# One fold matmul and denominators over equal rows for each chunk's sums, queries packed by tile on ScalarE, and other unit places in the last chunk but one

### Which function is being tuned?

```python
x = x + _L0_conv_ref(_gn(x), ...)
# second block, on _gn(x), b = 2, c = 32, n = 2304
q = _conv1x1(x, Wq, bq).reshape(b, c, n)
k = _conv1x1(x, Wk, bk).reshape(b, c, n)
v = _conv1x1(x, Wv, bv).reshape(b, c, n)
scores = jnp.einsum('bci,bcj->bij', q, k)
attn = jax.nn.softmax(scores, axis=-1)
out = jnp.einsum('bcj,bij->bci', v, attn)
x = x + out
```

### What does the change do?

Of the sums in bank 7, the denominators (32 equal rows) now go to the rows of the chunk's image, and the three groups of value sums to the other rows. One float32 matmul with a 128x32 selector folds the three groups; VectorE inverts the 32 equal rows of denominators over all 384 queries, multiplies and adds. ScalarE copies a chunk's queries into `qu`, one 128-column block for each tile, two chunks ahead, and the units load these instead of every third column of `qst`. In chunk 10 the units of chunk 11 run at steps 0 to 2 and its `max_parts` at step 3. The last weighted sums wait for one step's exponential sums at a time. In the lead the three `g_piece` calls come ahead of the three `g_piece_low`, and step 37 of the first block takes the other order of its three TensorE calls.

```diff
+LAST_UNITS_AT, LAST_PARTS_AT = [4, 4, 2, 0, 0, 0], 3
...
-COPY_AT, TOQ_AT, BACK_AT = 9, 3, 4
+COPY_AT, PACK_AT, FOLD_AT, BACK_AT = 9, 8, 3, 4
...
-                if step <= NT:
+                if step <= NT + 1:
                     fold_tile(step)
...
+                queries = qu[:, n % 2, t] if n else qst[b][0:96, CH * c + t:CH * (c + 1) + t - 2:IT]
+                mm(ps[:, unit_bank(k), 0:MAXU[u][1]], queries, kst[b][0:96, MAXU[u][0]:MAXU[u][0] + MAXU[u][1]],
                    start=True, stop=True).then_inc(S["a_mm"], 1)
...
+            def fold_groups(n):
+                b = n // NCH
                 pe.wait_ge(S["o_copied"], n + 1)
                 if n:
                     pe.wait_ge(S["o_done"], n)
                 projected(first_slot(n + 1) if n < 4 else second_slot(min(n, 8)))
-                for t in range(IT):
-                    last = mm(ps[:, 2, CH + (C + 1) * t:CH + (C + 1) * (t + 1)], fin[:, P * t:P * t + P], wt("selo"),
-                              start=True, stop=True)
-                last.then_inc(S["ot_mm"], 1)
-            def sums_back(n):
-                for t in range(IT):
-                    last = mm(ps[C * b:C * b + C, 2, P * t:P * t + P], onorm[:, t], wt("ident"), start=True, stop=True)
-                last.then_inc(S["o_back"], 1)
+                mm(ps[C * b:C * b + C, 2, 0:CH], wt("fold")[:, C * b:C * b + C], fin[:], start=True, stop=True)\
+                    .then_inc(S["o_back"], 1)
...
+                    if k == NK - 2:
+                        summed(k + h + 1)
+                    for f, g in enumerate(value_groups(b)):
+                        mm(ps[32 * g:32 * g + 32, 7, 0:CH], vst[n // NCH][:, GROUP * (s + h) + f],
                            ex[:, (GROUP * (k + h) + f) % EX], start=(s + h == 0), stop=(s + h == STEPS - 1))
-                    last = mm(ps[96:128, 7, 0:CH], wt("ones")[:, 0:C], es[:, (k + h) % ES], start=(s + h == 0),
+                    last = mm(ps[C * b:C * b + C, 7, 0:CH], wt("ones")[:, 0:C], es[:, (k + h) % ES], start=(s + h == 0),
                               stop=(s + h == STEPS - 1))
...
-                    if s == TOQ_AT and n >= 1:
-                        sums_to_queries(n - 1)
-                    if s == BACK_AT and n >= 1:
-                        sums_back(n - 1)
+                    if s == FOLD_AT and n >= 1:
+                        fold_groups(n - 1)
...
+            def pack_queries(n):
+                b, c = divmod(n, NCH)
+                if n >= 3:
+                    act.wait_ge(S["a_mm"], UNITS * (n - 1))
+                act.wait_ge(S["rest_done"], PROJ.index((b, 1, c)) - LOW_ON_DVE + 1)
+                nc.scalar.copy(qu[:, n % 2], qst[b][0:96, CH * c:CH * (c + 1)].rearrange("r (i t) -> r t i", t=IT))\
+                    .then_inc(S["q_packed"], 1)
...
             low_part(9)
+            pack_queries(1)
...
+                    if j == PACK_AT and n + 2 < NCH * B:
+                        pack_queries(n + 2)
...
-            g_piece(0)
-            g_piece(1)
-            g_piece_low(0)
-            g_piece(2)
-            g_piece_low(1)
-            g_piece_low(2)
+            for f in range(3):
+                g_piece(f)
+            for f in range(3):
+                g_piece_low(f)
...
-            def means(n):
-                own(V.reciprocal(rz2, o[:, :, C]))
-                own.wait()
-                V.tensor_tensor(onorm[:], o[:, :, 0:C], rz2.rearrange("p (t o) -> p t o", o=1).to_broadcast([P, IT, C]),
-                                ALU.mult).then_inc(S["ot_norm"], 1)
+            def denominators(n):
+                b = n // NCH
+                dve.wait_ge(S["o_copied"], n + 1)
+                V.reciprocal(rden[C * b:C * b + C], fin[C * b:C * b + C]).then_inc(S["o_den"], 1)
...
-                V.tensor_tensor(res[r, n % 2], ps[r, 2, 0:CH], x1[r, CH * c:CH * c + CH], ALU.add).then_inc(S["o_done"], 1)
+                dve.wait_ge(S["o_den"], n + 1)
+                own(V.tensor_tensor(rden[r], ps[r, 2, 0:CH], rden[r], ALU.mult))
+                own.wait()
+                V.tensor_tensor(res[r, n % 2], rden[r], x1[r, CH * c:CH * c + CH], ALU.add).then_inc(S["o_done"], 1)
...
-                    if p == PARTS_AT and n + 1 < NCH * B:
+                    if p == (LAST_PARTS_AT if n == NCH * B - 2 else PARTS_AT) and n + 1 < NCH * B:
                         max_parts(n + 1)
...
-                    if p == TOQ_AT and n >= 1:
-                        means(n - 1)
+                    if p == FOLD_AT and n >= 1:
+                        denominators(n - 1)
                     if p == BACK_AT and n >= 1:
                         finish(n - 1)
```

More of the change, by code:

```diff
@@ L90 @@
 _at = 0
-for _name, _n in [("ident", P), ("wall", P), ("sel", C), ("selo", C + 1), ("ones", SR), ("b1", 1),
+for _name, _n in [("ident", P), ("wall", P), ("sel", C), ("fold", 2 * C), ("ones", SR), ("b1", 1),
                   ("b2", 1), ("ba", 1), ("bd", 1), ("bq", 1), ("bk", 1), ("bv", 1), ("a1", 1), ("a2", 1), ("aa", 1),
@@ L213, in build @@
         fin = put("fin", [P, CH], F32, o); o += 4 * CH
-        onorm = put("onorm", [P, IT, C], F32, o); o += 4 * IT * C
+        rden = put("rden", [B * C, CH], F32, o_r)
         res = put("res", [B * C, 2, CH], F32, o); o += 8 * CH
         assert o <= o_r
+        qu = put("qu", [3 * C, 2, IT, P], F32R, o_r + 4 * CH)
         ps = ctx.enter_context(nc.psum_tensor("ps", [P, 8, 512], F32))
@@ L246, in build @@
         mhl = small[:, 160:172].rearrange("p (k j t) -> p k j t", k=2, t=IT)
-        rz2 = small[:, 186:189]
         bd6 = small[0:B * C, 184:185]
@@ L257, in build @@
             "tr_mm", "tr_copied", "col_part", "col_sum", "pv_mm", "pv_copied", "fin_mm", "x1_ready",
-            "gn1_ready", "rstd1_ready", "g1_ready", "g1_high", "g1_low", "xbv_ready", "proj_mm", "proj_hi", "proj_rest", "proj_done", "rest_done",
+            "gn1_ready", "rstd1_ready", "g1_ready", "g1_high", "g1_low", "xbv_ready", "proj_mm", "proj_hi", "proj_rest", "proj_done", "rest_done", "q_packed",
             "v_mm", "v_copied", "a_mm", "a_max", "m_parts", "m_row", "s_mm", "s_exp", "ex_sum", "ex_sum_dve", "o_mm", "o_copied",
-            "ot_mm", "ot_norm", "o_back", "o_done", "out_done0", "out_done1", "dve", "pool"]}
+            "o_den", "o_back", "o_done", "out_done0", "out_done1", "dve", "pool"]}
         block = ctx.enter_context(nc.Block())
@@ L732, in max_scores @@
                     projected(CHUNK_NEEDS[n])
+                    pe.wait_ge(S["q_packed"], n)
                 if k == THIRD_BANK_FROM:
@@ L736, in max_scores @@
                     pe.wait_ge(S["a_max"], last_unit_in_bank(k) + 1)
-                mm(ps[:, unit_bank(k), 0:MAXU[u][1]], qst[b][0:96, CH * c + t:CH * (c + 1) + t - 2:IT], kst[b][0:96, MAXU[u][0]:MAXU[u][0] + MAXU[u][1]],
+                queries = qu[:, n % 2, t] if n else qst[b][0:96, CH * c + t:CH * (c + 1) + t - 2:IT]
+                mm(ps[:, unit_bank(k), 0:MAXU[u][1]], queries, kst[b][0:96, MAXU[u][0]:MAXU[u][0] + MAXU[u][1]],
                    start=True, stop=True).then_inc(S["a_mm"], 1)
-            def sums_to_queries(n):
+            def fold_groups(n):
+                b = n // NCH
                 pe.wait_ge(S["o_copied"], n + 1)
@@ L745, in sums_to_queries @@
                 projected(first_slot(n + 1) if n < 4 else second_slot(min(n, 8)))
-                for t in range(IT):
-                    last = mm(ps[:, 2, CH + (C + 1) * t:CH + (C + 1) * (t + 1)], fin[:, P * t:P * t + P], wt("selo"),
-                              start=True, stop=True)
-                last.then_inc(S["ot_mm"], 1)
-            def sums_back(n):
-                b = n // NCH
-                pe.wait_ge(S["ot_norm"], n + 1)
-                for t in range(IT):
-                    last = mm(ps[C * b:C * b + C, 2, P * t:P * t + P], onorm[:, t], wt("ident"), start=True, stop=True)
-                last.then_inc(S["o_back"], 1)
+                mm(ps[C * b:C * b + C, 2, 0:CH], wt("fold")[:, C * b:C * b + C], fin[:], start=True, stop=True)\
+                    .then_inc(S["o_back"], 1)
             def scores(n, j):
@@ L771, in scores, with summed @@
                    start=True, stop=True).then_inc(S["s_mm"], 1)
+            def summed(steps):
+                pe.wait_ge(S["s_exp"], GROUP * steps)
+                on_dve = sum(sum_on_dve(i) for i in range(steps))
+                if on_dve:
+                    pe.wait_ge(S["ex_sum_dve"], on_dve)
+                pe.wait_ge(S["ex_sum"], steps - on_dve)
             def weighted_sums(k):
                 n, s = divmod(k, STEPS)
[L776 to L780, removed]
+                if k < NK - 2:
+                    summed(k + 2)
                 if k == 0:
@@ L784, in weighted_sums @@
                     pe.wait_ge(S["o_copied"], n)
+                b = n // NCH
                 for h in range(2):
-                    for f in range(GROUP):
-                        mm(ps[32 * f:32 * f + 32, 7, 0:CH], vst[n // NCH][:, GROUP * (s + h) + f],
```

(20 more changed lines are left out.)

### What did one profiled run look like?

The page is one execution under the profiler, slowest core; times in us unless marked ns, Lnnn a source line. Parts: engine busy times, 40 slices in busy tenths (PEclk is TensorE's granted clock), DMA queues, the critical chain, the costliest instruction groups (busy, mean ns, idle before and its releaser), DMA issues.

```text
span 405.7 us, 7142 instructions
## 1 busy us (share of the span) xinstructions
PE 366.8 (90%) x2414; PEld 279.2 (69%) x2414; DVE 300.2 (74%) x542; ACT 262.7 (65%) x603; POOL 250.5 (62%) x245
## 2 busy tenths in 40 slices
PE   3799997789899999879879999999999999999895
PEld 3687976789897888867447956666566666666542
DVE  4659358988888888879888677677678677768622
ACT  2564657689887788957265466766765665555561
POOL 4153374766667466662320388778778878888951
PEclk9699999999999999989999599999999999999999
DMA  5002510361010000000000000000000000000000
GB/s 145 0 2 31 87 51 0 86 83 43 11 35 19 25 27 25 29 0 2 2 0 0 0 3 2 7 7 0 6 6 7 0 8 6 2 6 7 7 1 10
DMA packets 6899, 7.97 MB, mean 20 GB/s; under 512 B 4240, under 2 KB 4880, under 8 KB 6704
## 3 DMA queue, kind: packets, MB, share of 16 engines
q1 hardware_dynamic: 6720, 7.39, 9.0%
q10 hardware_dynamic: 144, 0.14, 0.1%
HBM read 1.47 MB, written 0.59 MB: 5 GB/s over the span
## 4 chain that ended last, share of the span: by engine, by line
PE 60%; DVE 15%; ACT 9%; POOL 7%; issue 5%; DMA 2%; SPq 0%; DVEq 0%; ACTq 0%; POOLq 0%
PE ps L737 13%; PE ps L787 12%; PE ps L770 8%; PE ps L624 5%; PE ps L653 4%; PE ps L606 4%; POOL rsum L446 4%; POOL prob L421 3%; ACT yt L981 3%; DVE yb L1211 2%; PE ps L747 2%; DVE small L1250 2%; PE ps L756 2%; PE ps L589 2%; PE ps L705 2%
## 5 line engine op out<-in xcount | busy, mean ns | idle before, releaser
L1316 DVE TENSOR_REDUCE small<-ps 128x1 f32<-128x512 f32 (+1 forms) x180 | 107.3, 633 | 39.2 <-PE ps L737 36.7
L1052 ACT ACTIVATE ex<-ps 128x384 f32<-128x384 f32 x216 | 91.1, 492 | 58.2 <-PE ps L770 58.2
L466 POOL TENSOR_TENSOR es<-ex 128x384 f32<-128x384 f32 x69 | 69.5, 1007 | 42.7 <-PE ps L789 23.5
L469 POOL TENSOR_TENSOR es<-es,ex 128x384 f32<-128x384 f32 x69 | 69.5, 1007 | 5.4
L446 POOL TENSOR_TENSOR rsum<-rsum,prob 128x576 f32<-128x576 f32 x36 | 50.7, 1407 | 35.6 <-DVE rsum L1240 35.6
L737 PE MATMUL ps<-kst,qst 96*128 96x512 f32 (+1 forms) x180 | 70.0, 449 | 2.0 <-DVE qst L1309 1.2
L737 PEld LDWEIGHTS ps<-kst,qst 96*128 96x128 f32 x180 | 43.7, 256 | 25.2 <-DVE small L1316 21.2
L770 PE MATMUL ps<-qst,kst 98*128 98x384 f32 x216 | 54.9, 358 | 1.8 <-DMA qst<-small 1.6
L787 PE MATMUL ps<-ex,vst 128*32 128x384 f32 x432 | 53.7, 492 | 0.8 <-issue 0.8
L789 PE MATMUL ps<-es,wts 128*32 128x384 f32 x144 | 53.2, 492 | 0.0
L606 PE MATMUL ps<-yb,gt 120*128 120x120 f32 (+2 forms) x360 | 48.7, 283 | 3.7 <-ACT gt L907 1.4
(11 more groups left out here) (145 smaller groups left out, 585.2 us busy)
## 6 DMA issues: line engine op xcount, KB each, us to landing
prob<-prob SPq DMA_DIRECT2D x12, 252.0 KB, 2.8
mrest<-mst SPq DMA_DIRECT2D x6, 144.0 KB, 5.7
mst<-mst SPq DMA_DIRECT2D x4, 192.0 KB, 4.6
x<-in_x SPq DMA_DIRECT2D x2, 288.0 KB, 4.2
out<-res SPq DMA_DIRECT2D x12, 48.0 KB, 1.5
wts<-in_w SPq DMA_DIRECT2D x1, 512.0 KB, 5.4
wh<-wl SPq DMA_DIRECT2D x4, 108.0 KB, 3.3
qst<-small SPq DMA_DIRECT2D x24, 1.5 KB, 2.0
```

Of the source, the lines that this page charges most:

```text
L466: own(nc.gpsimd.tensor_tensor(v, ex[:, k % EX], ex[:, (k + 1) % EX], ALU.add))
L469: nc.gpsimd.tensor_tensor(v, v, ex[:, (k + 2) % EX], ALU.add).then_inc(S["ex_sum"], 1)
L1052: A(ex[:, k % EX], ps[:, 4 + k % 3, 0:CH], ACT.Exp).then_inc(S["s_exp"], 1)
L1316: V.reduce_max(mx[:, n % 2, t, u:u + 1], ps[:, unit_bank(k), 0:MAXU[u][1]], AX.X).then_inc(S["a_max"], 1)
```

### How long did it take before?

| | |
|---|---|
| median of 3 runs | 406.78 us (406.43 to 408.18) |
| profiled execution, its own time | 407.47 us |
| its span in the profile | 405.7 us |
| granted TensorE clock, mean share of full speed | 0.975 |
| busy: PE, DVE, ACT, POOL | 366.8, 300.2, 262.7, 250.5 us |

### What did the forecast say?

Expected VectorE's long reciprocal, passed on by the maxima's DMA, to bound the chunks: 406.8 + 22 - 2.5 + 1.5 us, less TensorE's gains, near 425; predicted 424 us, range 396 to 430, chance of slower 0.61.

### Faster or slower?

Change in run time: +8.8%.

The changed kernel took 442.55 us (median of 4 runs, 442.32 to 444.98), the kernel before 407.38 us beside it: 1.0878 times as long, 95% interval 1.0831 to 1.0925. The change made the kernel slower by 35 us.

The account below looks back on a forecast made before the run.

Parts of the forecast that it names:

- TensorE bounds the chunks before: In the chunks: the chain of waits runs almost wholly over TensorE; the change alone would gain it about 1 us a chunk.
- The reciprocal takes 3.3 us: VectorE's reciprocal of 384 elements, after the reductions of step 3: 3.3 us taken as likelier, replacing 0.45 us of old division.
- the two slopes: Reciprocal time per element on VectorE: 10 ns makes 3 to 4 us; the usual 1 ns makes 0.5 us, kernel 396.5 us.
- It is passed on through the splitting of the maxima and their DMA: Between step 3's reductions and the next chunk's scores: almost no slack, so nearly 2.9 us later, less 0.4 us, each chunk.
- two units wait behind the reciprocal: In each chunk units 7 and 8 wait for reductions behind the reciprocal, so the third bank does not help; no size given.
- Nine chunks lose 22 us in sum: Nearly 2.9 us of delay less 0.4 us gained by TensorE, for 9 chunks: +22 us.
- The sum: Whole kernel: 406.8 + 22 - 2.5 + 1.5 us, less a few tenths to 4 us for TensorE's gains, near 425 us.
- The lead: All that comes before the chunks: claimed unchanged.
- the early last units and split sums: At the ends of the kernel: save about 2.5 us, early fold gains included.
- the last reciprocal: On the tail: stands bare, for about 1.5 us more.

### Why the direction was right and the size was not

The main cause of the 35 us is one VectorE instruction in each chunk, the reciprocal of 32 rows of 384 denominators, 2.54 us where the old one of 3 elements took 0.17 us, and what follows from it twice over: matmuls of TensorE (the units, which find the maxima for a later chunk) wait behind it for their PSUM banks, and TensorE's clock then falls to half. With the wait filled by idle matmuls, so that the clock held, 16 of the 35 us came back; with the reciprocal alone added, the kernel before lost 29 us.

- **TensorE bounds the chunks before, and VectorE's new instruction would bound them after.** Right. Twelve reciprocals are 30.4 us, and the units' wait behind them is in the chain of waits. Adding the reciprocal alone to the kernel before took it from 406.64 to 435.84 us.
- **The reciprocal takes 3.3 us, by a slope of 10 ns an element from 154 ns for one and 174 ns for three.** The choice between the two slopes was right, the number was not: (2536 - 154) ns over 383 more elements is 6.2 ns each. The two short rows gave no true slope: beside a full reciprocal, the short one of three elements from PSUM took 144 ns. The Trainium skill, "VectorE: DVE Perf Modes", section "First, the fixed hardware budget", says that a reciprocal runs as an iterative division with a repeat count of 8; the trace fits that in so far as it is several times slower an element than a reduction (688 ns for 512), but its 6.2 ns is less than the 8.3 ns that an estimate makes of that count at the page's 0.96 GHz.
- **It is passed on through the splitting of the maxima and their DMA.** Wrong for the changed kernel. The DMA ends the wait in the kernel before with the reciprocal added. In the changed kernel it does not: there the fourth and fifth unit of each chunk wait 0.82 and 1.72 us for banks that VectorE has not reduced, and that wait is in the chain. With the maxima split ahead of the reciprocal, which should have given time back by the predicted path, the kernel got slower, 453.94 us. The prediction said that two units wait behind the reciprocal, but did not make that its path. The two paths end close together: the maxima were in place, by estimate from the issue at 327.0 us and 2.0 us to landing, 0.3 us before the fifth unit's wait was over.
- **Nine chunks lose 22 us in sum.** With the wait filled by idle matmuls, so that the clock held, they lost 21.5 us. The agreement is partly luck: the reciprocal is 0.8 us shorter than assumed, and against it stand a multiply of 0.53 us, which the sum had left out, and a final add that takes 1.14 us and not 0.55 us beside GpSimd's work. Both lie ahead of the reduction that the fifth unit waits for. So the longer wait is not the reciprocal's alone; how much of it these two passes cost was not measured.
- **The sum had no term for TensorE's clock.** This is the step that failed. The granted clock was 1.00 through the nine chunks before, and every term of the sum took it as it was, for a kernel that makes TensorE wait. In the changed kernel TensorE was busy 0.79 us in the 3 us of the wait, and in the 3 us from 1.7 us after the wait's end on, the granted clock was 0.50, 1.2 GHz and not 2.4. That doubled the pass of the value sums from 0.32 to 0.64 us. Filling the wait with idle matmuls took the kernel from 442.55 to 426.57 us and its nine chunks from 168.30 to 152.06 us with the clock at 1.00: 16.2 us. With the clock held, the forecast of 424 us would have been 2.6 us off, partly by luck as said. The Trainium skill, "TensorE: Matmul & The Clock Gate", section "What's actually happening", says that recent activity of TensorE decides between the two rates; the trace agrees, 0.50 behind the idle wait and 1.00 behind the filled one.
- **The lead (all that comes before the chunks) is unchanged; the early last units and split sums save some 2.5 us, and the last reciprocal costs 1.5 us.** The lead was wrong: ScalarE's first copy of sums, in the second chunk, came 2.8 us earlier, and 2.2 and 1.9 us earlier in the runs with the filled wait and with the later reciprocal. The ends had the right signs and were too large: the span from the tenth to the twelfth copy fell by 1.2 us, and the tail grew by 0.9 us. Of the 2.8 us, 2.1 us were gained before the second group norm's moments (VectorE at 200.73 us and not 202.80), where the order of step 37 is the only change in the engines' work; that cause is argued from the traces, no run isolates it.

What stays open is how fast the change would be without the long reciprocal. There is no time of the changed kernel with a short one, or with another pass of ordinary length, in its place. So the gain of the fold and of the packed queries was not measured by itself, and that the reciprocal causes the loss is shown by adding it to the kernel before, not by taking it out of the changed one. The trace shows only its parts: a weight load of a unit in the chunks fell from 252 to 200 ns, and two matmuls that take 0.83 us stand for twelve, six in 0.86 us and six in 0.82 us.

### What carries over to other kernels?

Ask of an elementwise pass not only how many instructions it saves but how many elements each lane has to divide: 384 denominators in each lane cost 2.54 us where three cost 0.17 us, and the 32 lanes only repeated the same ones. A long instruction on a helper engine, put between the reductions that free TensorE's banks, stopped TensorE here although that engine was only 76% busy on average. When a change makes TensorE wait, price the work behind the wait at the lower clock too. Filling the wait with idle matmuls gave back 16 of 35 us here.

### What did the runs show of the hardware?

- One reciprocal on VectorE: 154 ns for one element a lane, 2536 ns for 384, or 6.2 ns for each more. The same instruction took 2.53 or 2.54 us in every kernel that had it.
- TensorE's clock is not lost by every wait. In the kernel before with the reciprocal added, gaps of 0.99 us and 0.49 us with matmuls between them left it at 1.00. In the changed kernel gaps of 0.82 and 1.72 us with one unit between them, and with the reciprocal moved later one of 3.85 us, were followed by 0.50.
- The add of two SBUF tiles on VectorE took 1.14 us beside GpSimd's additions and 0.55 us in the last chunk, where GpSimd was done; the multiply that reads PSUM took 0.53 us beside them. The two rows of that overlap in the changed kernel:

```profile
327.53 1.14 DVE L1369 TENSOR_TENSOR res<-rden,x 32x384 f32<-32x384 f32 x1
328.33 1.19 POOL L471 TENSOR_TENSOR es<-es,ex 128x384 f32<-128x384 f32 x1
```

The same GpSimd addition took 1.01 us beside the reciprocal, which reads one SBUF tile. The Trainium skill, "GPSIMD Engine Reference", section "1. Specifications", row "SBUF interfaces", says that GpSimd's interfaces are shared with VectorE and that VectorE instructions with two SBUF inputs contend; the trace agrees: both of the rows above are longer, and the multiply with its PSUM operand is not.
